# A recommendation tower on eight cores: the order of the first transfers, and keys made on the chip

### Which function is being tuned?

```python
e = stack([tbl_f[ids[:, f]] for f in range(40)], axis=1)   # tables of 1000 to 125000 rows x 32
z = einsum('bke,kef,bkf->bk', e[:, I], W, e[:, J])         # all 780 pairs I < J, W: 780 x 32 x 32
h = concatenate([z, dense_ctx], axis=1)                    # 780 + 16 columns
h = maximum(h @ W_top1 + b_top1, 0)                        # 512
h = maximum(h @ W_top2 + b_top2, 0)                        # 256
y = h @ W_top3                                             # 1
```

### What was edited?

Keys are no longer transferred but written by four iotas on GpSimd, ahead of its gathers. The gather indices move from SyncE's queue to ScalarE's, where they take the place of the constants; the constants move to SyncE's queue behind the first weights. SyncE now waits for the first picked quad's indices to land before it issues the second quad's, and for the first quad's table to land before it issues anything after the second's.

```diff
-            sp.dma_start(ids_sb[:], ids).then_inc(ids_in, 16)
-            sp.dma_start(key_sb[:], keys).then_inc(keys_in, 16)
+
             picked(0)
             table(0)
+            sp.wait_ge(hot_ids_in[0], 16)
             picked(1)
             table(1)
+            sp.wait_ge(table_in[0], 16)
             picked(3)
             weights(WEIGHTS[0])
+            sp.dma_start(const_sb[:], consts).then_inc(consts_in, 16)
             table(3)
             picked(5)
...
         def _(pool):
+            for parts, at in ROWS_AT.items():
+                nc.gpsimd.iota(key_sb[:, at:at + parts], pattern=[[1, parts]], base=0, channel_multiplier=parts,
+                               allow_small_or_imprecise_dtypes=True)
+            for parts, at in MINUS_AT.items():
+                last = nc.gpsimd.iota(key_sb[:, at:at + parts], pattern=[[-1, parts]], base=0, channel_multiplier=-parts,
+                                      allow_small_or_imprecise_dtypes=True)
+            last.then_inc(keys_ready, 1)
             pool.wait_ge(ids_in, 16)
...
-            act.dma_start(const_sb[:], consts).then_inc(consts_in, 16)
-            act.wait_ge(keys_in, 16)
+            act.dma_start(ids_sb[:], ids).then_inc(ids_in, 16)
+            act.wait_ge(keys_ready, 1)
...
-            dve.wait_ge(keys_in, 16)
+            dve.wait_ge(keys_ready, 1)
             for n, k in FIRST_PARTS:
                 compare(n, k)
```

More of the change, by code:

```diff
@@ L142, with build @@
     == FIELDS * (FIELDS - 1) // 2
-def build(nc, ids, ids_hot, tables, tab, w, dense, keys, consts, top, out):
+def build(nc, ids, ids_hot, tables, tab, w, dense, consts, top, out):
     with ExitStack() as ctx:
@@ L177, in build @@
         t_ps = psum("t_ps", [P, 2, ROWS])
-        keys_in = sem("keys_in")
+        keys_ready = sem("keys_ready")
         consts_in = sem("consts_in")
@@ L583, in by_key @@
         return tab.reshape(P, U * PARTS[n], EMB)
-    keys = np.arange(P)[:, None]
     consts = np.zeros((P, CONSTS), np.float32)
@@ L590 @@
             consts[EMB * r:EMB * r + EMB, SEL_AT + EMB * i + U * i + r] = 1
-    key_in = np.zeros((P, KEY_COLS), np.float32)
-    for parts, at in ROWS_AT.items():
-        key_in[:, at:at + parts] = keys * parts + np.arange(parts)[None, :]
-        key_in[:, MINUS_AT[parts]:MINUS_AT[parts] + parts] = -(keys * parts + np.arange(parts)[None, :])
     top = np.zeros((P, TOP), w1_in.dtype)
@@ L607 @@
         given("dense_d", own[0]["dense_d"]),
-        given("keys_d", key_in),
         given("consts_d", consts),
```

### Where does the old version spend its time?

How to read it: one execution, slowest core, us unless ns; L and a number is a source line. 1 busy time by engine, 2 the same in 40 slices (tenths; PEclk the granted TensorE clock), 3 DMA queues, 4 the chain that set the end, 5 groups by cost and what they waited for, 6 DMA issues and landing times.

```text
span 133.5 us, 2469 instructions; the slowest of 8 cores (124.1 to 133.5 us)
## 1 busy us (share of the span) xinstructions
PE 105.5 (79%) x1062; PEld 56.3 (42%) x1062; DVE 78.1 (59%) x79; ACT 46.1 (35%) x57; POOL 39.9 (30%) x44
## 2 busy tenths in 40 slices
PE   0003929689969998699999699953999999999993
PEld 0001405364526443346544244520434554587870
DVE  0019964089137995497999497775389777600000
ACT  3014619778089992922931000101010000001323
POOL 0740853126524425246246225670000000000000
PEclk9999999999999999999999999995589999999999
DMA  3899960740532723804416940000000000000000
GB/s 93 134 317 283 315 223 27 245 177 9 165 150 10 261 107 39 347 20 106 165 10 108 421 203 15 10 15 5 0 0 5 0 0 5 0 0 0 0 0 0
DMA packets 4060, 13.32 MB, mean 100 GB/s; under 512 B 1217, under 2 KB 2002, under 8 KB 3794
## 3 DMA queue, kind: packets, MB, share of 16 engines
q1 hardware_dynamic: 2626, 12.32, 27.4%
q0 software_dynamic: 1280, 0.66, 3.8%
q10 hardware_dynamic: 144, 0.20, 0.4%
HBM read 13.17 MB, written 0.00 MB: 99 GB/s over the span
## 4 chain that ended last, share of the span: by engine, by line
PE 65%; DMA 8%; another core or an unknown queue 8%; ACT 7%; DVE 6%; issue 4%; SPq 1%; DVEq 0%
PE a_ps L344 26%; PE t_ps L317 13%; PE z_ps L358 11%; DMA hot_ids<-ids_hot_d 8%; DVE prod L515 6%; PE t_ps L375 5%; PE a_ps L375 5%; PE a_ps L409 3%; ACT apart L428 3%; ACT ones L435 2%; ACT et L444 1%; PE t_ps L327 1%; PE z_ps L415 1%; PE z_ps L363 1%
## 5 line engine op out<-in xcount | busy, mean ns | idle before, releaser
L515 DVE TENSOR_TENSOR prod<-a_ps,et 128x1024 f32<-128x1024 f32 x50 | 59.0, 1219 | 28.3 <-PE a_ps L344 24.9
L293 POOL DMA_INDIRECT raw<-tbl_d,ids_sb x40 | 39.7, 992 | 50.0 <-DMA raw<-tbl_d,ids_sb 40.3
L344 PE MATMUL a_ps<-et,w_sb 32*128 32x256 f32 (+1 forms) x400 | 37.0, 412 | 6.9 <-DVE prod L515 3.1
L344 PEld LDWEIGHTS a_ps<-et,w_sb 32*128 32x128 f32 (+1 forms) x400 | 23.9, 190 | 29.8 <-DVE prod L515 16.7
L317 PE MATMUL t_ps<-hot,table_sb 128*32 128x256 f32 x232 | 18.8, 417 | 14.9 <-DMA table_sb<-tab_d 12.1
L358 PE MATMUL z_ps<-prod,const_sb 128*32 128x512 f32 x192 | 27.8, 636 | 2.7 <-ACT zt L449 2.7
L498 DVE TENSOR_SCALAR hot<-hot_ids,key_sb 128x1024 f32<-128x1024 int32 x29 | 20.1, 747 | 10.6 <-DMA hot_ids<-ids_hot_d 9.5
L428 ACT ACTIVATE apart<-hot_ids,key_sb 128x1024 f32<-128x1024 int32 x17 | 19.3, 1137 | 7.0 <-DMA hot_ids<-ids_hot_d 7.0
L435 ACT ACTIVATE ones<-apart 128x1024 f32<-128x1024 f32 x17 | 18.0, 1058 | 0.5
L317 PEld LDWEIGHTS t_ps<-hot,table_sb 128*32 128x32 f32 x232 | 8.4, 119 | 21.8 <-DMA table_sb<-tab_d 12.1
L444 ACT ACTIVATE et<-t_ps 128x256 f32<-128x256 f32 x10 | 3.8, 382 | 39.6 <-PE t_ps L327 23.9
(11 more groups left out here) (16 smaller groups left out, 10.3 us busy)
## 6 DMA issues: line engine op xcount, KB each, us to landing
hot_ids<-ids_hot_d SPq DMA_DIRECT2D x5, 512.0 KB, 6.0
top_sb<-top_d SPq DMA_DIRECT2D x1, 2308.0 KB
table_sb<-tab_d SPq DMA_DIRECT2D x3, 640.0 KB, 6.1
w_sb<-w_d SPq DMA_DIRECT2D x1, 1216.0 KB, 5.8
table_sb<-tab_d SPq DMA_DIRECT2D x2, 512.0 KB, 10.0
w_sb<-w_d SPq DMA_DIRECT2D x1, 960.0 KB, 4.8
w_sb<-w_d SPq DMA_DIRECT2D x1, 832.0 KB, 4.5
w_sb<-w_d SPq DMA_DIRECT2D x1, 704.0 KB, 5.2
```

Source lines behind the costliest of these rows:

```text
L293: pool.indirect_dma_start(out=raw[:, i, t, EMB * u:EMB * u + EMB], out_offset=None, in_=tables[f], in_offset=bass.IndirectOffsetOnAxis(ap= ...
L344: last = mm(a_ps[:, 2 * (g % RING) + b, ROWS * h:ROWS * h + ROWS], w_sb[of, at:at + P], et[of, source, :], start=True, stop=True)
L515: nc.vector.tensor_tensor(to, of, met, ALU.mult).then_inc(a_free, 1)
```

### What were the times without the change?

| | us |
|---|---|
| kernel time, median of 3 (lowest to highest) | 137.82 (136.85 to 138.1) |
| time of the profiled execution | 135.3 |
| its span, slowest core (core 1) | 133.5 |
| spans of the eight cores | 130.6, 133.5, 131.4, 130.4, 129.2, 124.2, 128.5, 124.1 |
| TensorE busy | 105.5 (79%) |
| VectorE busy | 78.1 (59%) |
| ScalarE busy | 46.1 (35%) |
| GpSimd busy | 39.9 (30%) |
| share of the chain that ended last: TensorE | 65% |
| share of the chain: the DMA of broadcast indices | 8% |

### What did the forecast say?

The first picked quad's table was taken to hold TensorE on the core that sets the time. With it at 8 us, core 4-like cores gain 1 to 2 us, core 1 4: 137.8 less about 3.3 is 134.5 us, range 131.5 to 137.5.

### Faster or slower?

Slower: a run takes 1.9% more time than it did.

| | before | changed |
|---|---|---|
| kernel time, median of 20 runs each (us) | 138.22 (134.93 to 149.76) | 138.91 (137.39 to 152.34) |
| ratio, 95% interval | | 1.0189 (1.011 to 1.0269) |
| profiled execution, and its slowest core's span | 135.3, 133.5 | 138.65, 136.5 |
| first table there: first matmul, mean of eight cores | 10.1 | 7.6 |
| first fill, mean of eight cores | 23.4 | 20.8 |

The kernel did not become faster. The ratio leaves out runs that lie over 1.5% above their kernel's fastest (134.93 us before, 137.39 changed) or in which one die was slowed, and says 1.9% slower, while the medians of all 20 runs differ by 0.5%. The kernel's time exceeds the slowest core's span by 1.8 us before and by 2.1 us changed, almost alike in all runs whose spans are known, so 0.3 us of the difference lies outside the spans.

What follows compares the result with a forecast made beforehand.

Steps and rivals of the forecast that it cites:

- the first table: First picked quad's table, which releases TensorE: forecast to land at 8 us, against 12.12 on core 1 and 9.82 on core 4.
- the iotas cost nothing: Start of the kernel: the iotas run while the indices travel and so add no time.
- The 4 us that it expected on core 1: First table on core 1: 8 us forecast instead of 12.12, 4 us less.
- that the end follows the front: After the first fill: remaining TensorE and VectorE work merely starts earlier, so about 3.3 us come off the kernel's time.
- two small transfers: SyncE's queue ahead of the first indices: taking two small transfers off it makes the first issue about 0.9 us earlier.
- the slack for all 4 us: Third quad's gathered rows, complete at 21.81 us on core 1 before its first fill at 25.49: all 4 us can be gained.
- the 3.3 us that it took off the kernel's time: Whole kernel: 137.8 less about 3.3 gives the forecast 134.5 us.
- its shares: Gain by core, limited by the third quad's gathered rows: 1 to 2 us on core 4-like cores, all 4 on core 1.
- the wait for the second quad's indices stays hidden: After the first table: these indices are wanted only some 4 us later, so waiting for them should cost nothing.
- The rival written down: Slump not caused by the crowd, second quad 3 us late, constants hold TensorE: about 139 us; slower by over 1% given 0.09.
- the constants hold TensorE: Part of the rival: constants moved behind the first weights arrive late and hold TensorE; no size of its own.
- the slump: DMA in the fifth and sixth microsecond: only 66 and 74 GB/s; the rival says queued large transfers do not cause it.

Runs made afterwards that it cites:

- the last pair: Kernel before and changed kernel, each with TensorE not waiting for gathered rows and SyncE's queue waiting for ScalarE's copies instead of gathers: 143.84 and 146.41 us.

### Why was the prediction wrong?

The forecast was 134.5 us (131.5 to 137.5) with 0.72 for faster; the median was 138.91 us, ratio 1.0189 (1.011 to 1.0269).

**Right: the first table.** The prediction said that less traffic beside the first quad would bring its table to about 8 us. It came at 7.6 us on average of eight cores, for 10.1 before, and TensorE's first fill moved from 23.4 to 20.8 us. That the iotas cost nothing held too: four of them ran between 0.85 and 1.26 us, while the indices travelled. The 4 us that it expected on core 1 were a number of one core: its table came at 12.12 us, that of the other seven at 9.7 to 10.2.

**The step that failed: that the end follows the front (TensorE's stages up to the first fill), with the gathers standing still beside it.** The prediction called the gather indices one of two small transfers that the change takes out of the way, and it gave core 1 the slack for all 4 us after looking at the third quad's rows alone. Both halves were wrong, and the 3.3 us that it took off the kernel's time were not worked out from its shares. The gather indices are the start of the kernel's other long chain, 40 gathers of which at most two are under way after the first quad's. On ScalarE's queue, beside the first megabyte, they were usable at 6.7 us instead of 3.5 (mean of the first gather), and the two new waits issue the transfers behind the first table later (on core 1 the second quad's indices at 5.83 us for 2.59). The sixteenth gather had landed at 42.1 us for 40.5 before. That is where TensorE meets the chain: before, five cores of eight already waited there for the fifth quad's rows (quad 4), 1.5 to 6.1 us, and in the changed kernel seven did, 2.8 to 6.9 us. The transposes that end the wait start at 42.2 us on average for 41.5. The gain of 2.6 us had turned into a wait.

**A smaller step that failed: that the wait for the second quad's indices stays hidden.** ScalarE's first part of the second quad stands ahead of its copy of the first quad, which TensorE needs. With the indices issued only once the first quad's had landed, TensorE waited 0.9 to 2.4 us for that copy on the four cores of the die without stops, for 0.56 before, and with the two waits on SyncE's queue taken out 0.56 to 0.62 again. Of the 2.3 us by which the first table came earlier there, 1.7 were left at the first fill.

**The main cause, and what shows it.** In the changed kernel the chain of gathers, not the first table, sets the pace up to about 42 us, and the change made this chain no shorter. The chain that ended last consists of gathers for 61 to 82% of its first 45 us on all eight cores; before, it did on five, and on the other three the front still led. The comparisons are read on one die, whose cores run undisturbed; the cores of the other stop for 2 to 7 us several times, and the slowest of them sets the kernel's time. With the gathers started 7.6 us later still and the first table unchanged the kernel took 142.98 us, and the cores of the undisturbed die ended 4.9 us later, of which up to 1.6 us may be a later first fill. With TensorE freed of the gathered rows and SyncE's queue freed of its waits for gathers, the changed order was 1.7 us faster than the order before on the undisturbed die (118.8 us, 118.5 to 119.2, for 120.5, 119.6 to 120.7), all that its first fill was earlier. With only TensorE's wait taken out it was not (126.5 for 124.2 us on that die, 138.13 for 136.71 for the kernel), because SyncE's queue still held the indices of quad 7, the fifth picked one, until 16 gathers had landed, and TensorE waited for what needs them on seven cores. On the die that sets the kernel's time this is argued and not shown: with the gathers out of the way the changed order stayed the slower one there (kernel 146.41 for 143.84 us).

**Which half of the change delays the gathers is not shown.** With the indices put back at the head of SyncE's queue the ninth gather started at 19.0 us instead of 23.2, but the sixteenth landed at 42.3 us and the kernel took 140.09; with the two waits taken out instead it landed at 41.9 and the kernel took 138.90. One and the same order of transfers gave 42.1, 43.3 and 43.9 us in three profiles, and the order before 40.5 and 41.7, so 42 us belongs to neither.

**What stays open.** The gather chain explains why the gain is missing. By the spans of single cores the loss is 0 to 0.9 us on the undisturbed die and 0.6 to 0.7 us on the other, and a further 0.3 us lies outside the spans, for which no run gives a cause; the medians of all 20 runs are 0.7 us or 0.5% apart. The rest of the 1.9% that the ratio gives is not explained. The kernel's time is that of the slowest core of the die with stops, and these (5.95 us of VectorE at 92.9 us on core 0 of the changed kernel) have no releaser in the profile; the kernel before has them too (ScalarE 6.65 us at 91.5 on its core 1). Whether the changed order draws more of them was not shown. TensorE's clock falls behind the wait (on core 5, after 6.9 us of standing still, 0.66 of 2.4 GHz from 40 to 50 us, so partly the lower level of 1.2 GHz); with the wait partly filled by matmuls it stayed at 1.00 there and the next stage took 2.2 us less, 1.41 us of which went into the next wait for gathers, while the kernel took 140.57 us. How much the clock costs the kernel stays open.

**The other side.** The rival written down, that the second quad would land too late and the constants hold TensorE, gave the right direction and, at 139 us, nearly the number, for the most part by luck. It wanted the slump to stay, and on core 1 it went (247 and 198 GB/s for 66 and 74). It wanted the constants to hold TensorE, and they did not: the weight load of the first fill waited 1.05 us for them on core 0, but TensorE's own wait there was 0.59 us, for ScalarE's copy. Only the late second quad was real, and it cost about 1 us on the undisturbed die.

### What carries over to other kernels?

Before moving a transfer out of the way, ask what chain starts with it: 20 KB of indices can carry more of the kernel than 1 MB of tables. When an early wait is shortened, look for every later point at which the slower chain is met, in the program of each engine and in the DMA queue's own waits, not only at the next one. And where one group of cores sets the time, read a gain on it; taking both waits for gathers, TensorE's and SyncE's, out of the kernel before took 7.5 us off the cores of the undisturbed die (128.0 to 120.5) and added 4.9 us to the kernel (138.96 to 143.84).

### What did the runs show of the hardware?

A small transfer on a queue of its own did not overtake: on core 5 20 KB took 6.22 us beside two of 512 KB, and 2.47 us when issued ahead of them on their queue.

In each of the ten profiles the stops (idle time of VectorE or ScalarE of over 1 us that the profile puts down to no known releaser) lay on one die alone: die 0 in eight, die 1 in the two of the last pair, where the kernel before had its longer spans on die 1 too. Freed of both waits for gathers, in the two orders, the kernel ran on the four cores of one die in 118 to 122 us at a granted clock of 1.000 and on the others in 127 to 142 us at 0.937 to 0.987. What stops them no run here tells.
